# Fixed addresses in place of an engine loop for 400 counting matmuls of a graph kernel

**Profiler page.** The page is one execution under the profiler, slowest core; times in us unless marked ns, Lnnn a source line. Parts: engine busy times, 40 slices in busy tenths (PEclk is TensorE's granted clock), DMA queues, the critical chain, the costliest instruction groups (busy, mean ns, idle before and its releaser), DMA issues. The chain is left out here.

```text
span 8165.6 us, 139866 instructions
## 1 busy us (share of the span) xinstructions
PE 5867.6 (72%) x26169; PEld 4077.9 (50%) x26170; DVE 5682.2 (70%) x18472; ACT 2503.0 (31%) x8996; POOL 5550.6 (68%) x5466
## 2 busy tenths in 40 slices
PE   5666637999999999997566666666675666666664
PEld 3344425666666666665444444444454444444443
DVE  4889965888888888888655555555555566666666
ACT  0000003888888888885100000000030000000002
POOL 0576754777777777773377777777727777777774
PEclk9555558999999999998887888788797888888886
DMA  0000005333333333335544444444464444444444
GB/s 17 3 3 2 2 20 152 100 99 99 99 99 99 99 99 98 99 99 174 172 118 118 118 119 118 118 119 119 117 204 120 118 120 117 117 120 118 120 118 137
DMA packets 438692, 837.89 MB, mean 103 GB/s; under 512 B 107532, under 2 KB 277648, under 8 KB 438549
## 3 DMA queue, kind: packets, MB, share of 16 engines
q0 software_dynamic: 253440, 658.48, 28.8%
q1 hardware_dynamic: 159585, 152.80, 6.0%
q10 hardware_dynamic: 25591, 25.74, 0.9%
HBM read 741.73 MB, written 94.90 MB: 102 GB/s over the span
## 5 line engine op out<-in xcount | busy, mean ns | idle before, releaser
L1475 POOL DMA_INDIRECT rows_s<-through,wanted_s x3136 | 2973.0, 948 | 992.5 <-issue 930.9
L1986 PE MATMUL part_s<-rows_s,onehot_s 128*128 x6656 | 2187.0, 486 | 1422.8 <-ACTq L1941 1279.7
L1986 PEld LDWEIGHTS part_s<-rows_s,onehot_s 128*128 128x128 f32 x6656 | 1521.0, 239 | 2011.9 <-issue 1755.7
L1475 POOL DMA_INDIRECT rows<-table,wanted x1760 | 1817.8, 1033 | 546.2 <-issue 512.4
L2017 DVE SCALAR_TENSOR_TENSOR acc<-part_s,share,acc 128x256 f32 x1664 | 805.3, 484 | 749.0 <-PE part_s L1986 697.4
L1945 ACT ACTIVATE wanted_s<-row 128x4 int32 x768 | 157.6, 205 | 3755.1 <-DMA rows_s<-through,wanted_s 3161.8
L2020 DVE TENSOR_TENSOR acc<-acc,part_s 128x257 f32 x1664 | 704.0, 423 | 849.8 <-PE part_s L1986 832.6
L1610 ACT ACTIVATE weighted<-rows,weighted 128x128 f32<-128x128 f32 x3520 | 1076.0, 389 | 14.2
L2004 DVE TENSOR_SCALAR onehot_s<-ramp,spot 128x128 f32<-128x128 f32 x3328 | 1042.5, 314 | 0.1
L1658 PE MATMUL part<-weighted,onehot_g 128*128 128x258 f32 x3520 | 1038.0, 423 | 0.0
L784 POOL DMA_INDIRECT list<-moved_w,address_w x416 | 631.0, 1517 | 339.3 <-DVE moved_w L1024 150.4
(11 more groups left out here) (317 smaller groups left out, 6474.2 us busy)
## 6 DMA issues: line engine op xcount, KB each, us to landing
rows_s<-through,wanted_s POOLq DMA_INDIRECT x3136
rows<-table,wanted POOLq DMA_INDIRECT x1760
own<-table SPq DMA_DIRECT2D x14, 896.0 KB, 9.2
x<-total ACTq DMA_DIRECT2D x14, 896.0 KB, 8.4
through<-through_e ACTq DMA_DIRECT2D x14, 896.0 KB, 4.1
own_in_s<-x SPq DMA_DIRECT2D x98, 128.0 KB, 2.8
rest<-own_r_s SPq DMA_DIRECT2D x98, 128.0 KB
rest_m<-rest SPq DMA_DIRECT2D x14, 896.0 KB, 6.9
```

The source lines that it names most:

```text
L1475: pool.indirect_dma_start(out=k.rows[:, at, 0:width], out_offset=None, in_=table[:, :], in_offset=bass.IndirectOffsetOnAxis(ap=k.wanted[:, ...
L1986: pe.matmul(part[:, c, 0:WIDE], onehot[:, j % 4, c, :], k.rows[:, ds(at[c], 1), 0:WIDE], start=True, stop=True).then_inc(summed, 1)
```

**Old kernel.**

| | before |
|---|---|
| median of three runs | 8164.72 us |
| the profiled execution: its own time | 8167.22 us |
| the profiled execution: its span | 8165.6 us |
| TensorE matmul busy | 5867.6 us, 72% of the span, 26,169 instructions |
| VectorE busy | 5682.2 us, 70% |
| ScalarE busy | 2503.0 us, 31% |
| GpSimd busy | 5550.6 us, 68% |
| mean granted TensorE clock | 0.844 of full speed |
| instruction queues (two) | 76 packets, 0.87 MB |

**Task.**

```python
def reference(x, src, dst, ...):
    edge_index = jnp.stack([src, dst])
    x = _layernorm(x + _L0_gnn_ref(x, edge_index, W_w, W_b, a))       # attention over src
    x = _layernorm(x + _L1_gnn_ref(x, edge_index, W_l1, b1, W_r1, W_l2, b2, W_r2))  # mean over dst, twice
    return x

# first layer:  e = leaky_relu(s[src] + t[dst]); softmax of e within src; sum of alpha * Wh[dst] by src
# second layer: agg = segment_sum(x[src], dst) / max(deg, 1); agg @ W_l + b + x @ W_r, with relu between
```

**Change tried.** In both lists, all 200 matmuls stand in the program one after the other, with constant indices into `high_hot` and `low_hot`. Operands, their order, the accumulation in `pair_sum` and the semaphores are as before.

```diff
--- before.py
+++ after.py
@@ -242,23 +242,17 @@
 
             @block.tensor
             def _(pe):
-                def count(q, i, j, first=False, last=False):
-                    ins = pe.matmul(pair_sum[:, q, :], high_hot[:, ds(i * BATCH + j, 1), :, :].rearrange(
-                        "p o h c -> p (o h c)"), low_hot[:, ds(i * BATCH + j, 1), :, :].rearrange(
-                        "p o l c -> p (o l c)"), start=first, stop=last)
+                def count(q, n, first, last):
+                    ins = pe.matmul(pair_sum[:, q, :], high_hot[:, n, :, :].rearrange("p h c -> p (h c)"),
+                                    low_hot[:, n, :, :].rearrange("p l c -> p (l c)"), start=first, stop=last)
                     if last:
                         ins.then_inc(pairs_sum, 1)
 
-                turns_here = EC // (BATCH * BATCH)
+                batches = EC // BATCH
                 for q in range(LISTS):
                     pe.wait_ge(hots, q + 1)
-                    for j in range(BATCH):
-                        count(q, 0, j, first=(j == 0))
-                    with pe.Fori(1, turns_here - 1) as i:
-                        for j in range(BATCH):
-                            count(q, i, j)
-                    for j in range(BATCH):
-                        count(q, turns_here - 1, j, last=(j == BATCH - 1))
+                    for n in range(batches):
+                        count(q, n, first=(n == 0), last=(n == batches - 1))
                 pe.wait_ge(pairs_known, 1)
                 pe.matmul(by_block[:, :, :].rearrange("p q l -> p (q l)"), to_block[:, :],
                           pairs[:, :, :].rearrange("p q l -> p (q l)"), start=True, stop=True)
```

**Estimate beforehand.** The prediction took TensorE's instruction supply to bound the counting stage, with VectorE waiting twice; gains of 47 + 43.5 = 90.5 us gave 8074 us, and clock doubts (8083, 8087 us) moved the point to 8078 us, range 8066 to 8102 us.

**Outcome.** The edit saved 0.89% of the run time.

| | before | changed |
|---|---|---|
| median | 8164.94 us (4 runs) | 8095.05 us (4 runs, 8092.23 to 8098.86) |
| ratio | | 0.9911, 95% interval 0.9897 to 0.9924 |
| profiled execution: time, span | 8167.22 us, 8165.6 us | 8092.23 us, 8090.6 us |
| one count of 200 matmuls | 55.9 us | 17.5 us |
| VectorE waits for the count of list 0, list 1 | 52.1 us, 43.5 us | 13.7 us, 5.2 us |

By the medians the kernel became 69.9 us faster, by the interval 62 to 84 us; the spans of the two profiled executions differ by 75.0 us. The timeline of the changed kernel answers the earlier trace rows; its columns are start us, us, engine, line, operation and the idle time before it with what ended that.

The account below looks back on a forecast made before the run.

Parts of the forecast that it names:

- bound by TensorE's supply of instructions: Counting stage: instruction supply, not arithmetic, sets the pace; a loop matmul takes 300 ns, issue between turns included.
- Both lists lie on the path: Counting stage: all engines pass through it before the next, so both lists' gains count, 47 + 43.5 = 90.5 us.
- The cap of 43.5 us: Count of list 1: gives back at most VectorE's wait before line 352, since its other work then sets the end.
- 40 to 45 ns for a fixed matmul: Counts with constant addresses: at this rate 200 matmuls need 8 to 9 us a list, in place of 56 us.
- The stretch of 0.20 us with "x5": Fine stretch of the earlier profile: read as five matmul starts at full granted clock, 40 ns each.
- the 2.44 us of the sixteen at the head of a list: Matmuls opening a list: less 2.03 us for the loop's eight, the fixed eight were put at about 0.4 us.
- The granted clock of 1.00: Fine stretch of the earlier profile: full granted clock, taken to give 40 ns a fixed matmul in the count.
- the doubt about it: Count's clock may not hold: at twice 43 ns, 17 us a list, gain 39 us twice, 8087 us.
- The forecast's other price: Right after the counting stage, clock 0.56: 50 fixed matmuls take 3.75 us, 75 ns each; 15 us a list, 8083 us.
- Code supply as a rival: Counts in line: 400 matmuls with weight loads wait for instructions to be brought in; strongest way to slower, chance of slower 0.03.
- strong form: Code supply in the counts: over 300 ns a matmul, say 340 ns, 68 us a list in place of 56, 8189 us.
- milder form: Code supply in the counts: 100 to 150 ns a matmul, giving 8093 to 8113 us.

**Why the prediction was right in direction and promised 17 us too much.**

The measured 8095.05 us lies within the forecast range of 8066 to 8102 us; the point, 8078 us, promised 87 us and the medians gave 70.

**The main cause.** The forecast said that the count of before was bound by TensorE's supply of instructions and not by its arithmetic, and that is right. TensorE's sequencer had register instructions to execute for the operand addresses of each matmul of the loop; with fixed addresses a count of 200 matmuls fell from 55.9 to 17.5 us. In a test with more matmuls of the same shape, in engine loops of eight a turn, two matmuls started 245 ns apart with both addresses from the register, 134 ns with one and 48 ns with none; of the last, 96 took 4.90 us against 4.83 us for 96 in line. The clock was not the same in all three: the 245 ns were taken at the lower of TensorE's two clock levels, where a fixed matmul in line takes 87 ns, the 48 ns at the higher, and the 134 ns at both. So within a turn it is the register addresses that cost, and not the loop. The ends of the turns are the smaller part: keeping register addresses but making two turns of 92 out of 23 turns of 8 brought the stage's end forward by 15.5 us of the 76.0 us. How the 245 ns come about is shown only in part: the recorded register instructions of a matmul take 74 and 32 ns, and what fills the time between them is not in the trace. In the kernel before, the first eight matmuls, which have fixed addresses, went mostly at 86 to 87 ns while the sequencer already executed register instructions of the loop, from 43.40 us on; it got two matmuls ahead, these followed at 86 ns, the third at 117 ns, and the rest came at 245 ns. The Trainium skill, page "Advanced Engine Details and Errata", section "Sequencer Loop", says that engine instructions can be read and queued while a control instruction executes. The trace agrees as far as matmuls already queued ran on beside register instructions; that later ones were read meanwhile it doesn't show, as in the steady loop each matmul started only after its own register instructions.

**Both lists lie on the path: right.** The forecast counted the count of list 0 in full, since VectorE writes the shared one-hot tiles only after it, and that of list 1 up to the 43.5 us that VectorE waited. List 0 gave 37.7 us, list 1 gave 38.3 us, and with fixed addresses in list 0 alone the stage's end came 37.7 us earlier and the median 35.1 us. The cap of 43.5 us was not reached: VectorE still waits 5.2 us.

**40 to 45 ns for a fixed matmul: wrong, this is the step that failed.** It is 87 ns, so a list takes 17.5 us and not 8 to 9 us. Two readings misled. The stretch of 0.20 us with "x5" does not hold five starts: a window counts every instruction that overlaps it, a matmul is in flight for about 270 ns, and (200 + 270) / 87 is 5.4. And the 2.44 us of the sixteen at the head of a list, less 2.03 us for eight of the loop, does not leave 0.4 us for the fixed eight: the starts in the trace put the fixed eight at 0.71 us and the first turn's eight at 1.73 us, because the first of these followed sooner, 86 to 117 ns apart. The start times in the trace of before already had 86 to 87 ns. Put into the forecast's own sum, 17.5 us a list gives 38.4 + 38.4 us, or 8088 us, and the stage measured 76.0 us.

**The granted clock of 1.00: misread, and the doubt about it was right.** The forecast took the full level for the count because the profile printed 1.00 there, and gave 8087 us for a count at half of it. The count did run at the lower level, 1.2 GHz. With other matmuls put ahead of it the same 200 matmuls took 9.85 us, near the forecast's 8 to 9 us. Of two blocks of 96 matmuls of the count's shape, put behind it, the first went at 87 ns and the later one, right behind 160 narrower loads, at 48 ns; the profile printed 1.00 for both. Ahead of the first record that a trace holds of the clock (109.57 us in that trace, 127.7 us in the changed kernel) the printed 1.00 stands for no record. The forecast's other price, 75 ns for a matmul of 98 columns at a clock of 0.56, mixed two levels too: those 50 matmuls stood ahead of the fall to 0.50, and went at 80 to 85 ns until the first record, at 202.55 us, and at 42 to 49 ns behind it. The Trainium skill, page "TensorE: Matmul & The Clock Gate", section "LDWEIGHTS (loading the stationary operand)", gives a load of P columns as P / 1.2 ns; for 104 columns that makes, as an estimate from the page, 87 ns. The runs agree at the lower level; at the higher one matmuls with the same load started 48 ns apart, so there the measurement decides.

**Code supply as a rival: not seen.** Its strong form had matmuls in line cost over 300 ns, and its milder form, 100 ns each, gave 8093 us, which is near the measured time by coincidence. All 200 of a list went at 85 to 88 ns but for the first (107 ns), without a gap, and with other matmuls ahead of them the same 200 in line went at 48 ns; so it was the clock level and not the code that held them at 87 ns.

**What stays open.** The stage ends 76.0 us earlier, and the medians differ by 69.9 us in the first measurement and by 73.8 us in a later one, with 76 inside both intervals. The two traces of the first measurement say that hardly any of it was given back: the stage behind, in which GpSimd writes the sorted list (from the first to the last of its writes), took 900.4 us before and 901.5 us after, and the spans differ by 75.0 us. In the traces of the later kernels that stage took 907.5 to 919.0 us with the same work. No trace of the kernel before was taken beside them, so whether the chips differ or an earlier start can make that stage longer is open. With other matmuls ahead of the counts, the stage ended 13.05 us earlier than in the changed kernel beside it, while the median was 8.8 us lower with overlapping intervals.

**What to carry to other kernels.**

In an engine loop on TensorE look at the distance between starts, not at the busy share: if it is far above what the same matmul needs in line, the register addresses hold it, and unrolling pays where each matmul is short (87 against 245 ns here). An engine loop whose addresses are fixed cost nothing visible here, with eight matmuls a turn to cover its branch of 208 ns; with one operand's address from a register the distance was 134 ns, with two 245 ns. Before a rate is taken from a window, take the count of instructions in flight off it, or divide a long unbroken group by its number; and hold a printed clock against the distance of matmuls of a known width.

**What the runs showed that was not expected.**

- A run of 200 matmuls without a gap, 17.5 us long, stayed at 1.2 GHz from end to end, twice, and so did 192 more matmuls with 104 weight columns put right behind the second count. In 96 matmuls with 8 weight and 64 moving columns behind those, the distance fell from 53 to 29 ns, and the higher level lasted over the next 352.
- The distance of matmuls with 104 weight columns follows the level: 87 ns at the lower and 48 ns at the higher.
- The matmuls added ahead of the counts, 768 of them whose result nobody reads, brought the stage's end forward by 13.05 us.
